# Combine weights of a mixture-of-experts kernel spread over the partitions by DMA, in place of selection matmuls and VectorE copies

### Which function is being tuned?

```python
# layer 0: x is 8 x 128 tokens of 128 features, E = 8 experts, two of them per token
combine = sum(one_hot(topi, E) * topw[..., None], axis=-2)      # token x expert, two entries nonzero
h1 = gelu(einsum('bsd,edf->ebsf', mla_out, w1) + b1)            # 256 hidden columns
h2 = einsum('ebsf,efd->ebsd', h1, w2) + b2
out = hs + 0.3 * einsum('bse,ebsd->bsd', combine, h2)
# layer 1, the same without biases and without the 0.3
h = gelu(einsum('nc,ech->enh', xf, w1))                         # 512 hidden columns
y = einsum('enh,ehc->enc', h, w2)
out = x + einsum('ne,enc->nc', comb, y)
```

### What does the change do?

The eight combine weights of a token no longer go through TensorE and VectorE once per job. SyncE issues one DMA per expert and layer, whose source is the expert's one row of `comb_t` in SBUF (1,024 f32, 4 KB), read 128 times, and whose destination is all 128 partitions of one of four slots of `cbs` (512 KB written). A row waits until its layer's `comb_t` is written, and from the fifth on until the slot's last user has been weighed; `CB_BEFORE` says ahead of which expert-weight load each row stands in SyncE's program. The 32 selection matmuls, their 32 VectorE copies, the selection matrix with its load and its cast, and the split of the combine weights in two parts are gone; the factor 0.3 is now in the last operation of the routing.

```diff
+CB_RING = 4
+CB_BEFORE = {7: (0, 1), 8: (2, 3), 9: (4,), 10: (5, 6, 7), 11: (8, 9), 12: (10,), 13: (11,), 14: (12,), 15: (13,)}
...
-        cbs = sb("cbs", [128, 2, 512])
+        cbs = sb("cbs", [128, CB_RING, HALVES, HALF])
...
-        parts = sb("parts", [128, BATCH, 2 * E], FR)
-        comb_t = sb("comb_t", [16, HALVES, HALF], FR)
+        comb_t = sb("comb_t", [E, HALVES, HALF])
...
-            sp.dma_start(selp[:], sel_pack[:]).then_inc(ld_const, 16)
+            def combine_rows(k):
+                layer, e = divmod(k, E)
+                if e == 0:
+                    sp.wait_ge(comb_done, HALVES * (layer + 1))
+                if k >= CB_RING:
+                    sp.wait_ge(weighted_done, HALVES * (k - CB_RING + 1))
+                sp.dma_start(cbs[:, k % CB_RING, :, :].rearrange("p a b -> p (a b)"),
+                             bass.AP(tensor=comb_t[:].tensor, offset=comb_t[e:e + 1, :, :].offset,
+                                     ap=[[list(comb_t[:].ap[0])[0], 1], [0, 128], [1, TOK]])).then_inc(ld_cb[k % CB_RING], 16)
             for k in range(2 * E):
+                for n in CB_BEFORE.get(k, ()):
+                    combine_rows(n)
                 if k >= 2:
                     sp.wait_ge(w_done, k - 1)
...
+            for n in (14, 15):
+                combine_rows(n)
...
-            def broadcast(j):
-                _, e, half = JOBS[j]
-                if j >= 2:
-                    pe.wait_ge(cb_read, j - 1)
-                mm(bank[5 + j % 2][:], sel[:, 128 * e:128 * (e + 1)], comb_t[:, half, :]).then_inc(cb_mm, 1)
...
-                if fc == 0 and e > 0:
-                    broadcast(j)
...
-                link(v.tensor_tensor(one, one, inv.to_broadcast(wide), ALU.mult))
-                link(v.tensor_copy(parts[:, :, 0:E], one))
-                v.tensor_tensor(parts[:, :, E:2 * E], one, parts[:, :, 0:E].bitcast(F32),
-                                ALU.subtract).then_inc(parts_done, 1)
+                v.scalar_tensor_tensor(one, one, (MOE_SCALE, 1.0)[layer], inv.to_broadcast(wide),
+                                       ALU.mult, ALU.mult).then_inc(parts_done, 1)
...
-                dve.wait_ge(cb_read, j + 1)
+                k = j // HALVES
+                dve.wait_ge(ld_cb[k % CB_RING], 16 * (k // CB_RING + 1))
...
-            def broadcast_read(j):
-                dve.wait_ge(cb_mm, j + 1)
-                if j >= 2:
-                    dve.wait_ge(weighted_done, j - 1)
-                scale = (MOE_SCALE, 1.0)[JOBS[j][0]]
-                v.tensor_scalar(cbs[:, j % 2, :], bank[5 + j % 2][:], scale, None, ALU.mult).then_inc(cb_read, 1)
```

More of the change, by code:

```diff
@@ L62, with program @@
 START_FILL = (1, 4)
+CB_RING = 4
+CB_BEFORE = {7: (0, 1), 8: (2, 3), 9: (4,), 10: (5, 6, 7), 11: (8, 9), 12: (10,), 13: (11,), 14: (12,), 15: (13,)}
 FOLDED = BATCH - 3
 LAG = 2
-def program(nc, cond_pack, proj_pack, x_t, const_pack, sel_pack, w_layer0, w_layer1, out):
+def program(nc, cond_pack, proj_pack, x_t, const_pack, w_layer0, w_layer1, out):
     with ExitStack() as ctx:
@@ L81, in program @@
         projp = sb("projp", [128, PROJ_W])
-        cbs = sb("cbs", [128, 2, 512])
+        cbs = sb("cbs", [128, CB_RING, HALVES, HALF])
         xT = sb("xT", [128, TOK])
         const = sb("const", [128, CONST_W])
-        selp = sb("selp", [16, E * 128])
         raw = sb("raw", [128, 2, 1024])
@@ L103, in program @@
         ident16 = sb("ident16", [128, 128], F16)
-        sel = sb("sel", [16, E * 128], FR)
         probs = sb("probs", [128, 2, 4, 512])
@@ L171, in program @@
         stored = sem("stored")
-        zeros_made, sel_done = sem("zeros_made"), sem("sel_done")
+        zeros_made = sem("zeros_made")
         wstack_mm, wstack_done = sem("wstack_mm"), sem("wstack_done")
@@ L187, in program @@
         parts_tr, comb_done = sem("parts_tr"), sem("comb_done")
+        ld_cb = [sem(f"ld_cb{i}") for i in range(CB_RING)]
         w_done, h_mm, gelu_done, lo_done, y_mm = (
             sem("w_done"), sem("h_mm"), sem("gelu_done"), sem("lo_done"), sem("y_mm"))
-        cb_mm, cb_read, weighted_done, acc_done, x1_done = (
-            sem("cb_mm"), sem("cb_read"), sem("weighted_done"), sem("acc_done"), sem("x1_done"))
+        weighted_done, acc_done, x1_done = sem("weighted_done"), sem("acc_done"), sem("x1_done")
         kx_dup, far_sum, near_sum = sem("kx_dup"), sem("far_sum"), sem("near_sum")
@@ L367, in output_projection @@
                 pe.wait_ge(ao_done, b + 1)
-                pe.wait_ge(ld_const, 32)
+                pe.wait_ge(ld_const, 16)
                 mm(bank[7][:, 0:SEQ], C("ow"), ao[:, SEQ * b:SEQ * (b + 1)]).then_inc(mo_mm, 1)
@@ L431, in route @@
                     for t in range(PER_HALF):
-                        m = nc.tensor.transpose(bank[(0, 6)[half]][0:16, 128 * t:128 * (t + 1)],
-                                                parts[:, half * PER_HALF + t, :].bitcast(F32), C("ident"))
+                        m = nc.tensor.transpose(bank[(0, 6)[half]][0:E, 128 * t:128 * (t + 1)],
+                                                rt[:, 3, half * PER_HALF + t, :], C("ident"))
                     m.then_inc(parts_tr, 1)
-            def broadcast(j):
-                _, e, half = JOBS[j]
-                if j >= 2:
-                    pe.wait_ge(cb_read, j - 1)
-                mm(bank[5 + j % 2][:], sel[:, 128 * e:128 * (e + 1)], comb_t[:, half, :]).then_inc(cb_mm, 1)
             def modulated_keys(half):
@@ L495, in experts @@
                         first_product(c)
[L496 to L501, removed]
                     if c == first + LAG:
@@ L825, in _ @@
                     normalise(b - 2)
-            dve.wait_ge(ld_const, 32)
-            v.tensor_copy(sel[:], selp[:]).then_inc(sel_done, 1)
+            dve.wait_ge(ld_const, 16)
             normalise(BATCH - 2)
@@ L882, in routing @@
                     dve.wait_ge(parts_tr, layer * HALVES + half + 1)
-                    v.tensor_copy(comb_t[:, half, :], bank[(0, 6)[half]][0:16, :]).then_inc(comb_done, 1)
-                broadcast_read(layer * JOBS_PER_LAYER)
+                    v.tensor_copy(comb_t[:, half, :], bank[(0, 6)[half]][0:E, :]).then_inc(comb_done, 1)
                 weigh(layer * JOBS_PER_LAYER)
-                broadcast_read(layer * JOBS_PER_LAYER + 1)
             def weigh(j):
                 dve.wait_ge(y_mm, END_CHUNK[j])
-                dve.wait_ge(cb_read, j + 1)
+                k = j // HALVES
+                dve.wait_ge(ld_cb[k % CB_RING], 16 * (k // CB_RING + 1))
                 if j >= 2 and by_gpsimd(j - 2):
@@ L896, in weigh @@
                 if layer == 0:
-                    ins = v.scalar_tensor_tensor(weighted[:, j % 2, :], y, C("b2")[:, e:e + 1], cbs[:, j % 2, :],
+                    ins = v.scalar_tensor_tensor(weighted[:, j % 2, :], y, C("b2")[:, e:e + 1], cbs[:, k % CB_RING, half, :],
                                                  ALU.add, ALU.mult)
                 else:
-                    ins = v.tensor_tensor(weighted[:, j % 2, :], y, cbs[:, j % 2, :], ALU.mult)
+                    ins = v.tensor_tensor(weighted[:, j % 2, :], y, cbs[:, k % CB_RING, half, :], ALU.mult)
                 ins.then_inc(weighted_done, 1)
@@ L931, in experts @@
                     j, fc = CHUNK_LIST[c - LAG]
-                    if fc == 0 and j >= first_job + HALVES:
-                        broadcast_read(j)
                     if END_CHUNK[j] == c - LAG + 1 and j > first_job:
@@ L1095, in _ @@
                 if k == 0:
-                    pool.wait_ge(ld_const, 32)
+                    pool.wait_ge(ld_const, 16)
                     for w, name in enumerate(("wk_t", "wo_t")):
@@ L1176 @@
         t["L0_ffn_b1"].reshape(E * CHUNKS[0], 128).T, t["L0_ffn_b2"].T, t["L0_ffn_o_b"][:, None], t["L1_cond_o_b"][:, None]], 1)
-    sel = np.zeros((2, E, E, 128), f32)
-    for e in range(E):
-        sel[:, e, e] = 1.0
-    sel_pack = sel.reshape(16, E * 128)
     def expert_weights(w1, w2, chunks):
@@ L1187 @@
         "cond_pack": cond_pack, "proj_pack": proj_pack, "x_t": t["x"].reshape(TOK, D).T,
-        "const_pack": const_pack, "sel_pack": sel_pack,
+        "const_pack": const_pack,
         "w_layer0": expert_weights(t["L0_ffn_w1"], t["L0_ffn_w2"], CHUNKS[0]),
```

### Where does the old version spend its time?

The page is one execution under the profiler, slowest core; times in us unless marked ns, Lnnn a source line. Parts: engine busy times, 40 slices in busy tenths (PEclk is TensorE's granted clock), DMA queues, the critical chain, the costliest instruction groups (busy, mean ns, idle before and its releaser), DMA issues.

```text
span 335.1 us, 4513 instructions
## 1 busy us (share of the span) xinstructions
PE 277.6 (83%) x1593; PEld 205.1 (61%) x1593; DVE 232.4 (69%) x390; ACT 164.6 (49%) x327; POOL 106.2 (32%) x84
## 2 busy tenths in 40 slices
PE   5859599888889889999930658677989999999994
PEld 1447366566675657677520658675867777777773
DVE  2198745545624888777899999995686766667665
ACT  1036434444444757777421012116747677676772
POOL 4283000000000065563700641692043742752210
PEclk9565555555555999999975598799999999999998
DMA  7632000000000003020020000002002202000001
GB/s 169 217 103 85 3 2 1 2 0 2 2 0 2 0 8 118 1 65 0 1 65 1 0 0 0 2 0 63 2 0 64 63 3 63 0 2 0 0 3 64
DMA packets 3157, 9.82 MB, mean 29 GB/s; under 512 B 365, under 2 KB 365, under 8 KB 3069
## 3 DMA queue, kind: packets, MB, share of 16 engines
q1 hardware_dynamic: 3134, 9.52, 9.7%
HBM read 8.99 MB, written 0.52 MB: 28 GB/s over the span
## 4 chain that ended last, share of the span: by engine, by line
PE 61%; DVE 25%; ACT 5%; issue 4%; DMA 3%; POOL 2%; ACTq 0%; DVEq 0%; POOLq 0%
PE bank L255 60%; DVE negm L813 5%; DVE early L951 3%; DVE val L958 3%; DMA early<-in_cond_pack 3%; DVE probs L1005 2%; DVE val L968 2%; DVE bank L973 1%; DVE bank L986 1%; POOL probs L1107 1%; DVE g_lo L913 1%; POOL probs L1114 1%; ACT L559 1%; DVE val L980 1%; DVE cbs L922 1%
## 5 line engine op out<-in xcount | busy, mean ns | idle before, releaser
L913 DVE TENSOR_TENSOR g_lo<-bank,g_hi 128x512 fp32r<-128x512 f32 x96 | 66.2, 690 | 41.4 <-ACT bank L559 40.1
L1079 POOL TENSOR_TENSOR x<-x,weighted 128x512 f32<-128x512 f32 x26 | 33.6, 1292 | 77.5 <-DVE weighted L900 58.8
L559 ACT ACTIVATE g_hi<-bank 128x512 fp32r<-128x512 f32 x64 | 38.3, 599 | 28.9 <-PE bank L255 28.9
L255 PE MATMUL bank<-const,probs 128*128 128x128 f32 x184 | 28.1, 323 | 26.0 <-POOL probs L1114 26.0
L255 PE MATMUL bank<-g_hi,w_hi 128*128 128x512 f32 x96 | 41.2, 430 | 3.9 <-DVE g_lo L913 3.5
L255 PEld LDWEIGHTS bank<-const,probs 128*128 128x128 f32 x184 | 26.9, 236 | 26.5 <-POOL probs L1114 16.2
L255 PE MATMUL bank<-mo_hi,w_hi 128*128 128x512 f32 x96 | 38.7, 403 | 0.0
L559 ACT ACTIVATE bank<-bank 128x512 f32<-128x512 f32 x64 | 38.0, 594 | 0.0
L255 PE MATMUL bank<-mo_lo,w_hi 128*128 128x512 f32 x96 | 37.8, 394 | 0.0
L255 PE MATMUL bank<-mo_hi,w_lo 128*128 128x512 f32 x96 | 37.8, 394 | 0.0
L255 PE MATMUL bank<-g_hi,w_lo 128*128 128x512 f32 x96 | 37.5, 391 | 0.0
(11 more groups left out here) (140 smaller groups left out, 485.9 us busy)
## 6 DMA issues: line engine op xcount, KB each, us to landing
raw<-in_w_layer SPq DMA_DIRECT2D x8, 512.0 KB, 3.6
raw<-in_w_layer SPq DMA_DIRECT2D x8, 256.0 KB, 2.6
early<-in_cond_pack SPq DMA_DIRECT2D x1, 1145.6 KB
xT<-in_x_t SPq DMA_DIRECT2D x1, 512.0 KB, 10.2
out_t<-x SPq DMA_DIRECT2D x2, 256.0 KB, 2.1
const<-in_const_pack SPq DMA_DIRECT2D x1, 469.0 KB, 11.0
projp<-in_proj_pack SPq DMA_DIRECT2D x1, 449.5 KB, 9.4
selp<-in_sel_pack SPq DMA_DIRECT2D x1, 64.0 KB, 10.9
```

The lines of the kernel that those rows point to most:

```text
L255: return nc.tensor.matmul(dst, lhs, rhs, start=start, stop=stop, **kw)
L559: return nc.scalar.activation(dst, src, func, **kw)
L913: v.tensor_tensor(g_lo[:, c % 3, :], bank[1 + c % 3][:], g_hi[:, c % 3, :].bitcast(F32), ALU.subtract).then_inc(lo_done, 1)
L1079: p.tensor_tensor(x1[:, tokens], before[:, tokens], weighted[:, j % 2, :], ALU.add).then_inc(acc_done, 1)
```

### How long did it take before?

| what | value |
|---|---|
| time, median of three runs | 337.27 us (336.37 to 339.28) |
| the profiled execution's own time | 336.96 us |
| its span | 335.1 us |
| PE busy | 277.6 us (83%) |
| DVE busy | 232.4 us (69%) |
| ACT busy | 164.6 us (49%) |
| POOL busy | 106.2 us (32%) |
| chain that ended last | PE 61%, DVE 25%, ACT 5%, issue 4%, DMA 3%, POOL 2% |
| mean DMA rate | 29 GB/s |

### What was expected?

It took reads of one SBUF partition, about 26 GB/s for all engines, to bound both expert stages: 337 + 112 + 77 = 526 us, with the saved matmuls hidden. It predicted 525 us, range 332 to 550 us.

### Faster or slower?

The kernel now needs 53.0% more time.

The kernel after the change took 515.94 us (median of 4 runs, 515.55 to 516.97); the kernel before, run beside it, 336.82 us. The ratio is 1.530, with a 95% interval of 1.524 to 1.537: 179 us slower. The profiled execution's span is 514.1 us.

The account below looks back on a forecast made before the run.

Parts of the forecast that it names:

- likeliest case: Both expert stages wait for rows read from one partition; 526 us by the sum, chance 0.62 for slower by over 1%.
- the other case: Reading one row is as fast as any load; 335 us, chances 0.2 within 1%, 0.18 faster by over 1%.
- the size of a transfer: Each 512 KB row broadcast: one partition gives all readers about one engine's 26 GB/s, so 20 us, eight take 162 us.
- Layer 0: First expert stage: rows start at 117 us, last arrives at 281 us where the stage ended at 169 us, +112 us.
- Layer 1: Second expert stage: rows ready at 244 us, last arrives at 408 us against last weighing at 331.2 us, +77 us.
- The saving is hidden: Both expert stages: the 28 selection matmuls taken out, worth 6.9 us, gain nothing because they hide in the wait.
- The other side: Both expert stages: transfers take about 4 us and keep up; 335 us, chances 0.2 within 1%, 0.18 faster.
- The first term: TensorE in both stages' steady part: 28 selection matmuls saved at 0.245 us each, 6.9 us less.
- The second term: Start of each expert stage: some 2.3 us lost waiting for the first row, 4.6 us more in all.

### Why was the prediction right?

The prediction was 525 us (332 to 550), the measured time 515.94 us. Its likeliest case came about, and for the reason that it gave; two of the prices in its account of the other case were wrong. The range spans both cases, so that the time lies within it says little; the mechanism and the size of a transfer are what was tested.

**The cause.** Each of the 16 new DMAs reads a 4 KB row out of one SBUF partition 128 times, and one partition gives all 16 DMA engines together 27 GB/s. Half a row landed after 11.9 us and a whole one after 21.6 us, a slope of 27.0 GB/s. The eight rows of a layer take 155 us, where its stage took 52 and 87 us before, so both stages wait for them. The same transfers with their 512 KB read from 128 partitions in place of one landed after 2.9 us at the least and took the kernel to 326.04 us, so the single source partition is worth 190 us, more than the whole slowdown of 179 us. The limit is one that neighbouring partitions share: with each transfer read from partitions 0 to 7 the kernel took 379.88 us (49 GB/s), from partitions 0, 4, 8 to 28 it took 335.42 us (113 GB/s).

**The size of a transfer.** The prediction took one partition to give what one DMA engine carried at best in the first loads, 26 GB/s, so 20.2 us. Measured is 19.4 us and 2.2 us to start and land. An engine's own rate as the bound of a shared source was a guess that no row of the trace backed; that it came out only 4% low is luck. The Trainium skill's page "SBUF — State Buffer", section "Door 1: The DMA port swizzle", has 27.6 GB/s for one port; the measured 27.0 GB/s agrees with it, and the prediction's estimate by it was 517 us.

**Layer 0.** Predicted +112 us, measured +106.9 us from the rows' being ready to the end of the stage. The eight transfers came one after another without a pause, as assumed, but took 155.2 us in place of the predicted 164 us with the landing. Against that, the prediction let the stage end with the last landing, where 3.6 us of work still follow. The two errors partly cancel.

**Layer 1.** Predicted +77 us, measured +73.4 us. Here TensorE alone needs 10 us for an expert, about half a transfer, so the same eight transfers cost less. They took 155.4 us, again under 164 us, and the last weighing began 5.1 us after the last landing, where the prediction had nothing.

**The saving is hidden.** Said and true: TensorE lacks 32 matmuls, but it was busy in only 15.9 of the 45 us from 150 to 195 us.

**The other side was mispriced, in both terms.** It put the saving at 28 x 0.245 = 6.9 us, the loss at the start of the stages at 2 x 2.3 us, and came to 335 us. With transfers that keep up (the 128 source partitions) the kernel took 326.04 us, 10 us faster than the kernel before and below even the 332 us at which the range began. The first term took a selection matmul for an average one. Put back alone on TensorE in that kernel, 28 matmuls of its shape cost 18 to 19 us. In the trace one of them lengthens three intervals between matmul starts to 0.32, 0.43 and 0.34 us where two of 0.23 us would stand without it, 0.63 us more, or 17.6 us for 28. The second term was too small as well: the kernel with the matmuls put back, where TensorE's work is the same as before, took 345.12 us, about 8 us over the kernel before. Its stages last 3.7 and 4.5 us longer, counted from when the rows are ready. Of these 8.2 us only 2.7 us are the longer wait for the first weighing, less than the 4.6 us predicted. The other 5.4 us, put at nothing, lie in TensorE's clock: the engine stood still for 4.06 and 3.25 us while the row was on its way, its granted clock fell from 1.00 to 0.50 (1.2 GHz) for about 3 and 7 us, and there the matmuls began 0.43 us apart in place of 0.23 us, 14 in 6 us where the kernel before began 25. Read from the traces, a fast source is worth 17.6 us less some 8 us, about 10 us, which is what the kernel with 128 source partitions gained. VectorE's copies, put back alone, took the kernel from 326.04 to 327.40 us, within the spread of its runs: the prediction had rightly said that VectorE is not the limit.

### What carries over to other kernels?

Ask of a broadcast by DMA not only how many bytes it writes but how many partitions it reads: here one partition gave 27 GB/s to all engines together, and 512 KB landed after 21.6 us where a spread source landed after 2.9 us. A DMA share of 0.9 or more beside a rate of some 27 GB/s is the sign of it. And price a matmul that differs from its neighbours by the gaps between starts on both sides of it, not by its duration or by the average. A wait of 3 to 4 us put ahead of a dense stretch of matmuls can cost more than itself: here 2.7 us of added waiting brought 5.4 us at the lower clock.

### What did the runs show of the hardware that was not expected?

SyncE itself was held up. The instruction that issues a row's DMA lasted 15.2 us at the median and 17.6 us at most, where it took 0.47 us at the median with 128 source partitions; the weight load behind the first two rows took 15.5 us to issue. So a slow transfer also delayed the issue of what follows, not only its landing. What in the queue holds it back was not tried.

Eight source partitions four apart gave 113 GB/s where only rows moved, while 128 partitions gave more than 180 GB/s (512 KB landed in 2.9 us, all of it counted) and 410 GB/s at a DMA share of 1.02 from 117 to 118 us. The share with the eight was 0.49, which fits with eight of the 16 engines at work. The Trainium skill's page "DMA: Bandwidth & Descriptors", section "Why a DMA increments its semaphore by 16 and not by 1", says that a DMA uses the largest number of engines, up to 16, that divides the slowest dimension of both its source and its destination, which would be eight here (8 and 128); the share agrees. Why each of them then carried some 14 GB/s, about half of the 26 GB/s that an engine carried from 128 partitions, is open; the destination partitions that they write at one time were not varied.
